# All gates after the first round by transfer, in a two-layer transformer kernel

**Trace summary.** The page is one execution under the profiler, slowest core; times in us unless marked ns, Lnnn a source line. Parts: engine busy times, 40 slices in busy tenths (PEclk is TensorE's granted clock), DMA queues, the critical chain, the costliest instruction groups (busy, mean ns, idle before and its releaser), DMA issues.

```text
span 420.0 us, 5426 instructions
## 1 busy us (share of the span) xinstructions
PE 389.0 (93%) x1742; PEld 286.7 (68%) x1742; DVE 351.3 (84%) x484; ACT 272.1 (65%) x416; POOL 132.5 (32%) x125
## 2 busy tenths in 40 slices
PE   0889999999788899899888999999999999999996
PEld 0767776677554445577666777777887788878784
DVE  2895868977894757986699899998999889999996
ACT  1742445654366663877656788887888787866772
POOL 3153356632011496451033213332322242310000
PEclk9996999999999999999999999999999999999999
DMA  6401111112002033039976599759995899951831
GB/s 188 149 2 37 38 39 40 38 56 100 1 13 63 0 102 102 0 89 215 223 180 152 134 220 199 163 142 225 210 200 144 171 211 222 214 143 41 192 69 51
DMA packets 26300, 50.20 MB, mean 120 GB/s; under 512 B 2447, under 2 KB 6567, under 8 KB 26271
## 3 DMA queue, kind: packets, MB, share of 16 engines
q1 hardware_dynamic: 24759, 47.99, 48.4%
q10 hardware_dynamic: 1512, 1.86, 1.4%
HBM read 48.04 MB, written 1.02 MB: 117 GB/s over the span
## 4 chain that ended last, share of the span: by engine, by line
PE 70%; DVE 14%; issue 7%; ACT 6%; ACTq 1%; DMA 1%; POOL 1%; DVEq 0%; POOLq 0%
PE psum L1262 21%; PE psum L1264 18%; PE psum L1263 18%; PE psum L1464 2%; DVE hw L1218 2%; PE psum L1495 1%; DVE stacks L1222 1%; DVE values_room L1218 1%; PE psum L1432 1%; PE psum L1272 1%; ACT par_hi L832 1%; ACT stacks L832 1%; DVE stacks L991 1%; DVE stats L891 1%; PE psum L1366 1%
## 5 line engine op out<-in xcount | busy, mean ns | idle before, releaser
L1262 PE MATMUL psum<-xT_hi,w_hi 128*128 128x512 f32 x224 | 94.5, 422 | 2.9 <-ACT silu_out L826 1.3
L1264 PE MATMUL psum<-xT_hi,w_lo 128*128 128x512 f32 x224 | 89.7, 401 | 0.0
L1263 PE MATMUL psum<-xT_lo,w_hi 128*128 128x512 f32 x224 | 89.5, 400 | 0.0
L1222 DVE TENSOR_TENSOR stacks<-hw,stacks 128x1024 fp32r<-128x1024 f32 x40 | 51.6, 1291 | 10.1 <-ACT stacks L832 9.8
L1262 PEld LDWEIGHTS psum<-xT_hi,w_hi 128*128 128x128 f32 x224 | 42.8, 191 | 22.8 <-issue 5.8
L832 ACT ACTIVATE stacks<-hw 128x1024 fp32r<-128x1024 f32 x40 | 42.3, 1057 | 13.1 <-DVE hw L1218 13.1
L1264 PEld LDWEIGHTS psum<-xT_hi,w_lo 128*128 128x128 f32 x224 | 43.0, 192 | 10.4
L1263 PEld LDWEIGHTS psum<-xT_lo,w_hi 128*128 128x128 f32 x224 | 43.0, 192 | 8.1 <-issue 0.2
L554 POOL TENSOR_TENSOR w_lo<-raw,w_hi 128x512 fp32r<-128x512 f32 x15 | 26.9, 1791 | 50.5 <-ACT w_hi L841 50.5
L557 POOL TENSOR_TENSOR h_all<-raw,h_all 128x512 fp32r<-128x512 f32 x12 | 19.0, 1586 | 71.1 <-ACT h_all L850 71.1
L1262 PE MATMUL psum<-stacks,h_all 128*128 128x512 f32 x96 | 38.5, 401 | 2.7 <-DVE stacks L1222 2.7
(11 more groups left out here) (263 smaller groups left out, 838.5 us busy)
## 6 DMA issues: line engine op xcount, KB each, us to landing
raw<-w_in SPq DMA_DIRECT2D x20, 512.0 KB, 4.5
turned<-gate_dram SPq DMA_DIRECT2D x20, 512.0 KB, 7.9
more_room<-gate_dram SPq DMA_DIRECT2D x20, 512.0 KB, 8.0
gate<-gate_dram SPq DMA_DIRECT2D x20, 512.0 KB, 9.2
raw<-w_in SPq DMA_DIRECT2D x8, 384.0 KB, 3.1
par<-split_in ACTq DMA_DIRECT2D x1, 528.0 KB, 9.0
resid<-x SPq DMA_DIRECT2D x1, 512.0 KB, 4.3
stacks<-gated SPq DMA_DIRECT2D x8, 64.0 KB, 2.0
```

What stands on the lines that cost most here:

```text
L1222: dve.tensor_tensor(h1_lo[w % NH1], weighed[w % NHW], h1_hi[w % NH1].bitcast(F32), ALU.subtract)\
L1262: mm(dst, wh, rh, start=start, stop=False)
L1263: mm(dst, wh, rl, start=False, stop=False)
L1264: return mm(dst, wl, rh, start=False, stop=stop)
```

**Old kernel.**

| what | value |
|---|---|
| median of 3 runs | 419.55 us (416.79 to 420.1) |
| profiled execution | 421.83 us, its span 420.0 us |
| TensorE matmul busy | 389.0 us (93%) |
| VectorE busy | 351.3 us (84%) |
| ScalarE, GpSimd busy | 272.1 us (65%), 132.5 us (32%) |
| chain that ended last | PE 70%, DVE 14%, issue 7%, ACT 6% |
| queue of SyncE (q1) | 47.99 MB, 48.4% of 16 engines' span |
| 200 to 220 us | PE busy 17.68 us, granted clock 1.00 |
| 220 to 240 us | PE busy 18.21 us, granted clock 0.91 |
| 240 to 380 us | PE busy in all of each 20 us stretch, DVE 17.42 to 20.00 us |

**Reference program.**

```python
# x: 2 x 512 tokens of width 128
x = x + conv_memory(ctx, layernorm(x))
x = x + experts8(layernorm(x))                       # 8 experts, top 2
x = x + attention(layernorm(x), ctx_1024, ctx_1024)  # 16 heads of 8; "@ Wo.T + bo" at its end
h = layernorm(x)
probs = sigmoid(h @ router_w.T + expert_bias)        # 160 experts
top_w, top_idx = top_k(probs, 8); top_w = top_w / sum(top_w) * 2.5
h1 = silu(einsum('th,eih->eti', h, w_gate))          # inner width 64
routed = einsum('eti,ehi->th', h1 * combine.T[:, :, None], w_down)
x = x + routed + silu(h @ w_gate_shared.T) @ w_down_shared.T
```

**Change tried.** The gates of every round but the first now come by DMA. Those of the first block of 40 experts (rounds 4, 8, 12 and 16) are compacted by two matmuls, copied by ScalarE and stored beside the others in DRAM. In the last layer ScalarE rounds the up weights one half later and rounds units 2 and 3 earlier. The output bias of the attention is added on TensorE and not on VectorE. The third normalisation, the router and the shared gate go half by half, and the stacking of the queries is split differently over two queues.

```diff
+SCALAR_FROM, HIGH_UPS_LATER = 5, 4
+BLOCK_AT = 3
...
-            return (r - r // KT - 1) * 2 + half
+            return (r - 1) * 2 + half
...
             for r in range(2, ROUNDS1):
+                if r == KT:
+                    sp.wait_ge(block_rows_ready, 1)
+                    sp.dma_start(gate_dram[KE:E1, :], gate_rows[0:BLOCK, :]).then_inc(gate_rows_stored, 16)
+                    sp.wait_ge(gate_rows_stored, 32)
                 for half in range(2):
-                    if r % KT > 0:
-                        spread_gates(r, half)
+                    spread_gates(r, half)
                     if half == 0 and r + NUP < ROUNDS1:
                         load_weights(r + NUP)
...
             def high_ups(h):
 
-                r, i = divmod(h + 1, 2 * PER1)
+                r, i = divmod(h + 1 - HIGH_UPS_LATER, 2 * PER1)
...
-                    if i < 2 and k > 0:
+                    if k == 0 and i >= 2:
+                        high1(i)
+                    if i < 2 and k > 1:
                         high1(2 * k + i)
+                if k == BLOCK_AT + 1:
+                    act.wait_ge(block_psum, 1)
+                    act.wait_ge(gate_rows_stored, 16)
+                    act.activation(gate_rows[0:BLOCK, :].rearrange("p (h t) -> p h t", h=2), psum[0:BLOCK, 2:4, :], ACT.Copy)\
+                        .then_inc(block_rows_ready, 1)
...
-                if i == H + 1:
-                    step(dve.tensor_tensor(resid[:, :, :], resid[:, :, :],
-                                           rows[:, BO:BO + P].unsqueeze(1).broadcast_to([P, NT, P]), ALU.add))
...
-            dve.wait_ge(xT_psum, 6)
-            dve.tensor_copy(xT[:, HALF:2 * HALF], bank[1]).then_inc(xT_ready[1], 1)
...
-                if r % KT == 0:
-                    dve.wait_ge(l1_gates, period_gates(w))
+                if r == 0:
+                    dve.wait_ge(l1_gates, half + 1)
...
+            def output_bias(b):
+                pe.wait_ge(bo_lo_ready, 1)
+                if b == 0:
+                    pe.wait_ge(oT_ready[0], 1)
+                at = bank[(1, 5)[b]].rearrange("p (n d) -> p n d", d=P)
+                for i, part in enumerate((bo_hi, bo_lo)):
+                    mm(at, ones_row[:, :], part[:, :].unsqueeze(1).broadcast_to([1, NT // B, P]), start=i == 0, stop=False)
...
             turn_output(1)
+            output_bias(1)
+            project(1)
             unread(2, 7)
-            project(1)
-            unread(6, 7)
...
+            transpose_rows(3 * NT + B, 0, NT // 2)
+            expert_bias()
+            router1(range(NT // 2))
+            transpose_rows(3 * NT + B, NT // 2, NT)
+            shared_gates(0)
+            router1(range(NT // 2, NT))
+            shared_gates(1)
             pe.wait_ge(xT_lo_ready, 6)
...
+            def gate_block():
+                pe.wait_ge(l1_hw, PER1)
+                for half in range(2):
+                    last = mm(bank[2 + half][0:BLOCK, :], sel1[:, P:P + BLOCK], combT1[:, half * HALF:(half + 1) * HALF],
+                              start=True, stop=True)
+                last.then_inc(block_psum, 1)
...
             for k in range(UNITS1 // 2):
-                if k > 1 and k // 2 % KT == 0:
-                    gates1(2 * k)
+                if k == BLOCK_AT:
+                    gate_block()
```

More of the change, by code:

```diff
@@ L51 @@
 ODD_AT, COMB_AT, GATES_AT, SHARED_AT, HIGH_AT, GATES_NEXT_AT = 6, 7, 8, 10, 9, 12
-SCALAR_FROM = 5
+SCALAR_FROM, HIGH_UPS_LATER = 5, 4
+BLOCK_AT = 3
 GATE_SETS = ((0, 3), (3, 6), (6, 8))
@@ L137, in build_program @@
         eb_lo = sb("eb_lo", [1, E1], F32R)
+        bo_hi = sb("bo_hi", [1, P], F32R)
+        bo_lo = sb("bo_lo", [1, P], F32R)
         best1 = sb("best1", [P, NT, TOP])
@@ L151, in build_program @@
         pv_sb = turned[:, 0:2 * HALF].rearrange("p (i q) -> p i q", i=2)
-        inv = sb("inv", [P, 2, NT // B, HG])
+        inv = lg0[:, 0:NT // 2, :].rearrange("p n e -> p (n e)").rearrange("p (a t h) -> p a t h", a=2, t=NT // B)
         onat = turned[:, 2 * HALF:4 * HALF].rearrange("p (n d) -> p n d", d=P)
@@ L163, in build_program @@
         sel = [sb(f"sel{s}", [P, P], BF16) for s in range(2)]
-        sel1 = sb("sels1", [P, SELS, P], BF16)
+        sel1 = sb("sels1", [P, P + BLOCK], BF16)
         silu_out = sb("silu_out", [P, 2, HALF])
@@ L277, in build_program @@
         eb_lo_ready = sem("eb_lo_ready")
+        bo_hi_ready = sem("bo_hi_ready")
+        bo_lo_ready = sem("bo_lo_ready")
         keys_ready = sem("keys_ready")
@@ L300, in build_program @@
         gate_rows_stored = sem("gate_rows_stored")
+        block_psum = sem("block_psum")
+        block_rows_ready = sem("block_rows_ready")
         l1_spread = [sem(f"l1_spread{slot}") for slot in range(NSPREAD)]
@@ L372, in by_cell @@
             return a[:, t0:t1, 0:BLOCK].rearrange("p n (g e) -> p n g e", e=EC)
-        def period_gates(w):
-            r, half, _ = pairs_of(w)
-            return r // KT * 2 + half + 1
         def spread_index(r, half):
-            return (r - r // KT - 1) * 2 + half
+            return (r - 1) * 2 + half
         def spread_units(n):
-            r, half = n // 2 + n // (2 * (KT - 1)) + 1, n % 2
+            r, half = n // 2 + 1, n % 2
             return PER1 * r + 2 * half + 2
@@ L435, in stack_queries1 @@
                 sp.wait_ge(q1_hi_ready, 1)
[L436 to L440, removed]
+                for g in range(GROUPS):
+                    sp.dma_start(q_stack[0:HG * D, g, T:2 * T].bitcast(F32),
+                                 q1_hi[g * HG * D:(g + 1) * HG * D, :].bitcast(F32)).then_inc(q1_stacked, 16)
+                sp.wait_ge(q1_lo_ready, 1)
+                for g in range(GROUPS):
+                    sp.dma_start(q_stack[HG * D:2 * HG * D, g, T:2 * T].bitcast(F32),
+                                 q1_lo[g * HG * D:(g + 1) * HG * D, :].bitcast(F32)).then_inc(q1_stacked, 16)
             def load_weights(r):
@@ L457, in spread_gates @@
                     sp.wait_ge(combT1_psum, 1)
-                rows_of = gate_dram.rearrange("(k g q i) t -> k q i g t", k=KT - 1, g=ROW_GROUPS, i=2)
+                rows_of = gate_dram.rearrange("(k g q i) t -> k q i g t", k=KT, g=ROW_GROUPS, i=2)
                 for i in range(2):
-                    src = rows_of[r % KT - 1, r // KT, i, :, half * HALF:(half + 1) * HALF]
+                    src = rows_of[(r - 1) % KT, r // KT, i, :, half * HALF:(half + 1) * HALF]
                     sp.dma_start(spread[slot][i * INTER:(i + 1) * INTER, :].rearrange("p (g t) -> p g t", g=ROW_GROUPS),
                                  src.unsqueeze(0).broadcast_to([INTER, ROW_GROUPS, HALF])).then_inc(l1_spread[slot], 16)
-            sp.dma_start(sel1[:, :, :].rearrange("p q c -> p (q c)"), sel1_in.bitcast(BF16)).then_inc(l1_sel_loaded, 16)
+            sp.dma_start(sel1[:, :], sel1_in.bitcast(BF16)).then_inc(l1_sel_loaded, 16)
             for r in range(2):
@@ L470, in _ @@
             sp.wait_ge(gate_rows_ready, 2)
-            sp.dma_start(gate_dram, gate_rows[:, :]).then_inc(gate_rows_stored, 16)
+            sp.dma_start(gate_dram[0:KE, :], gate_rows[:, :]).then_inc(gate_rows_stored, 16)
             sp.wait_ge(gate_rows_stored, 16)
@@ L572, in bias_low @@
                 pool.wait_ge(eb_lo_ready, 1)
+                pool.wait_ge(bo_hi_ready, 1)
+                pool.tensor_tensor(bo_lo[:, :], rows[0:1, BO:BO + P], bo_hi[:, :].bitcast(F32), ALU.subtract)\
+                    .then_inc(bo_lo_ready, 1)
             def queries1_low():
@@ L637, in _ @@
             bias_low()
-            maxima_parts(0)
+            for t in range(2):
+                maxima_parts(t)
             queries1_low()
             pool.wait_ge(q1_lo_ready, 1)
-            for t in range(1, NT):
+            for t in range(2, NT):
                 maxima_parts(t)
@@ L695, in _ @@
             act.activation(eb_hi[:, :], rows[0:1, EB:EB + E1], ACT.Copy).then_inc(eb_hi_ready, 1)
+            act.activation(bo_hi[:, :], rows[0:1, BO:BO + P], ACT.Copy).then_inc(bo_hi_ready, 1)
             act.wait_ge(par_late_loaded, 16)
@@ L757, in _ @@
             act.activation(q1_full, bank[6], ACT.Identity, bias=bias).then_inc(q1_full_ready, 1)
-            act.wait_ge(q1_lo_ready, 1)
+            act.wait_ge(q1_hi_ready, 1)
             for g in range(GROUPS):
-                act.dma_start(q_stack[HG * D:2 * HG * D, g, T:2 * T].bitcast(F32), q1_lo[g * HG * D:(g + 1) * HG * D, :].bitcast(F32))\
-                    .then_inc(q1_stacked, 16)
+                act.dma_start(q_stack[2 * HG * D:STACK, g, T:2 * T].bitcast(F32),
+                              q1_hi[g * HG * D:(g + 1) * HG * D, :].bitcast(F32)).then_inc(q1_stacked, 16)
             def maxima(g):
@@ L783, in _, with full_half @@
             act.activation(oT[:, T:2 * T], bank[1], ACT.Copy).then_inc(oT_ready[1], 1)
-            for half in range(2):
-                ln_std_half(3, half)
-            full_then_high(3, 2)
+            def full_half(half):
```

(67 more changed lines are left out.)

**Outcome.** Change in run time: +1.5%.

| kernel | median | ratio to the kernel before (95% interval) |
|---|---|---|
| before | 419.35 us (416.79 to 420.1, 4 runs) | 1 |
| changed | 425.68 us (423.18 to 427.25, 4 runs) | 1.0147 (1.0101 to 1.0192) |

The change makes the kernel slower by about 1.5%, some 6 us. Single executions of one kernel spread over several microseconds: the profiled one of the changed kernel took 423.18 us and is the fastest of its four, that of the kernel before took 421.83 us and is slower than its median, so the two traces show only 1.4 us of the difference.

What follows compares the result with a forecast made beforehand. TensorE and VectorE were taken as nearly level in the expert rounds, with gate transfers close to the DMA's limit. 3 us saved ahead of the rounds less 1 us lost in them gave 2 us faster: 417.5 us, between 411 and 426.

Steps and rivals of the forecast that it cites:

- TensorE was to save up to 3.4 us: In the expert rounds, removing eight groups of gate matmuls saves some 0.4 us each, 3.4 us at most.
- VectorE was to lose 0.07 us in each of 38 halves: In the expert rounds, VectorE meets SBUF gates in all rounds: 0.07 us more for some 38 halves, 2.7 us.
- the sum: Whole kernel: 3 us saved ahead of the rounds, 1 us lost in them, so 2 us faster.
- The rounds were to lose 1 us net: In the expert rounds, TensorE's saving and the losses were taken as cancelling to about 1 us slower.
- The transfers were to cost 2 us: In the rounds, transfers rise from 30 to 38 MB; slots and late rounds absorb part, 2 us lost.
- the strongest way to the other side: Rounds: transfers become the limit, 6.2 us a half, kernel near 427 us; slower by over 1% had chance 0.24.
- Ahead of the rounds: Before the expert rounds: earlier top-8, bias off VectorE and ScalarE's new order save 3 us.
- The half on ScalarE's order: Between 200 and 240 us, ScalarE's new order may fill part of TensorE's 4 us idle: 1.5 us saved.

**Why the prediction was wrong.**

The forecast was 417.5 us, 2 us faster; the measured median is 425.68 us. The main cause of the loss is that the gates of rounds 4, 8, 12 and 16 now lie in SBUF: VectorE's multiplications by them are held by GpSimd's weight subtractions, and VectorE, at 98% busy, sets the pace. With the gates put back in PSUM and everything else of the change kept, the kernel took 417.65 us (ratio 0.9989, 0.9955 to 1.0022). With a quarter of the gate bytes left out and the subtractions whole it stayed at 424.69 us (ratio 1.0129), so it is not the bytes. With the gates still transferred and GpSimd's subtractions cut to an eighth it had the ratio 0.9988 (0.9949 to 1.0028), against 1.0147 for the changed kernel; that cut also removes the holds that the kernel before had.

The last layer has 80 units: 20 rounds, each of two halves, each of two units. A unit's start is the start of VectorE's multiplication by its gates. The two subtractions of GpSimd in a round, first in the kernel before, a half (some 5.7 us) apart, then in the changed kernel, in one half:

```profile
308.80 1.51 POOL L554 TENSOR_TENSOR w_lo<-raw,w_hi 128x512 fp32r<-128x512 f32 x1 [4.22 <-ACT w_hi L841]
314.37 1.68 POOL L557 TENSOR_TENSOR par_lo<-raw,par_hi 128x512 fp32r<-128x512 f32 x1 [4.05 <-ACT par_hi L850]
```

```profile
289.66 1.91 POOL L561 TENSOR_TENSOR w_lo<-raw,w_hi 128x512 fp32r<-128x512 f32 x1 [7.51 <-ACT w_hi L861]
291.54 2.28 POOL L564 TENSOR_TENSOR h_all<-raw,h_all 128x512 fp32r<-128x512 f32 x1
```

Step by step:

- TensorE was to save up to 3.4 us, as eight groups of gate matmuls go. The groups went, but this was no saving. TensorE was not the limit in the changed kernel: it ran 371 matmuls in a stretch of 90 us in which it ran 389 once both the subtractions and the transfers were cut. So nothing of the 3.4 us reached the end.
- VectorE was to lose 0.07 us in each of 38 halves, 2.7 us in all, by meeting SBUF gates in every round. This is right in mechanism, and it is the term that was sized wrongly. It took the pace of a half with SBUF gates from the kernel before, 5.73 us, where GpSimd's two subtractions of a round fell into different halves. The later rounding of the up weights, a part of the change that the sum did not connect with this term, lets both fall into one half. That half takes 6.76 us beside one of 4.92 us: 5.84 us a half. Before, each held half hid VectorE's 0.20 us wait for ScalarE; now the free half shows it. From unit 8 to unit 64 the changed kernel needed 163.8 us against 159.8 us, 4.0 us more, and 1.2 us more from there to the end: 5.1 us in all, where the sum had 2.7 us. Rounding early again did not cure this: with the gates transferred it left units 8 to 64 at 164.2 us, with faster steady rounds but waits of ScalarE and VectorE in rounds 4 and 5.
- The rounds were to lose 1 us net. Here the saving was set against the loss though they sit on different engines; in a stage where one engine is full, only that engine's sum counts. The 5.1 us lost from unit 8 on had no saving beside them.
- The transfers were to cost 2 us and, as the strongest way to the other side, to become the limit near 427 us. The time came near that, but by chance: the mechanism was another. Cutting the bytes from 229 to 179 GB/s left two rounds at 23.36 us, so the 2 us of this term are not shown either. The transfers are the second limit: with the subtractions short, VectorE waited for them, and only with both cuts did TensorE set the pace (410.66 us). The DMA moved 229 GB/s over 90 us, more than the 212 GB/s taken from one stretch of the kernel before. The gate transfers grew from 31.5 to 39.8 MB; the 30 and 38 MB of the sum count 512 KB as half a MB.
- Ahead of the rounds, routing by halves, the bias on TensorE and ScalarE's new order were to give 3 us. In the total this is not shown: all of it with the gates left in PSUM has the ratio 0.9989, which cannot be told from none. In the profiled executions the first top-8 operation starts 4.4 us earlier than in the kernel before (166.55 against 170.93 us), but from there to the first multiplication by gates it takes 14.2 us and not 11.9 us, so that one starts 2.1 us earlier; and that point moves by 4.7 us among the changed kernels profiled here. The half on ScalarE's order did come: units 0 to 8 fell from 28.05 to 26.38 us and went back to 28.12 us with the early rounding. There ScalarE waits for a weights' transfer, 2.85 us (3.42 us in the kernel before, and 4.28 us with PSUM gates and early rounding). The later rounding is worth 0.8% with PSUM gates (ratio 0.9989 against 1.0065), though it slows the steady rounds, where the two subtractions now fall together: units 8 to 64 took 161.0 us with it and 159.3 us without.

What stays open: the transfers cost 1.6%, about 6.6 us; the traces show 3.8 us of it in rounds 4, 8, 12 and 16, 0.7 us in units 0 to 8 and 1.1 us ahead of unit 0, which is within the spread there. The rest was not located; it may lie in executions that were not profiled. Of round 4's 1.55 us a part may be the queue of SyncE, which stands still for the store of the first block before it issues the next gates, with nothing issued behind it (its waits from 205 to 240 us):

```profile
SPq L465 <- DMA gate_dram<-gate_rows: 4.3, 1, 4.3
```

That was not tried alone.

**What to carry to other kernels.**

Before an operand is moved from PSUM to SBUF to relieve TensorE, look at which engine is full and what runs beside it: here 0.4 us of TensorE a group was bought with operations of VectorE that GpSimd can hold for 1.1 us. A pace read from the kernel before holds only while the helper engine's work falls where it did; add the full engine's operations one by one for the new order. When two resources are near their limit, cut each alone and both together: here a quarter of the gate bytes was worth 0.5 us in 56 units under the first limit, and 1.6% of the kernel without it. Work that waits for a transfer, put early into the queue of an engine that works in program order, holds up everything behind it (here ScalarE, by up to 4.28 us); put it where its data have landed.

**What the runs showed of the hardware.**

- An operation of VectorE with two SBUF operands goes from 1.22 us to 2.32 us beside a subtraction of GpSimd, and GpSimd's goes from 1.30 us to 1.92 or 2.28 us; with one operand in PSUM both stay at 1.22 and 1.30 us. The starts and ends fit one engine standing still while the other runs.
- Gate and weight transfers of 512 KB from DRAM (from 240 to 340 us 10714 packets for 22.79 MB, 2.1 KB each on average) held 229 GB/s at a DMA share of 1.05 for 90 us (270 to 360 us); the gates' landing then took a median of 11.4 us, against 6.3 us at 179 GB/s with gate transfers of 384 KB (tile turned, 240 to 340 us).
- Four bf16 gate matmuls of 30 rows each, on different row groups, start and give way to the next matmul within 0.33 us (185.38 to 185.71), where full 128-row float32r matmuls start 0.23 us apart (184.82 and 185.05): they run side by side, so taking them away saves little.
